# Fillers moved between the attention heads, a split copy, and reordered transposes in a four-layer Flamingo-style kernel

## The chip, the cores and the metric

The kernel runs on all 8 NeuronCores of one Trainium2 chip (two dies of four cores). Each core computes two of the 16 batch entries on its own, without exchanging anything. The metric is the time on the device, in microseconds (us), of the slowest core. In the text PE is TensorE, DVE is VectorE, ACT is ScalarE, POOL is GpSimd and SP is the queue from which all DMAs are issued.

## The reference

`x` is [16, 100, 256]: 16 entries of 100 tokens. `ctx` is [16, 361, 256]. Four layers follow each other, each of a gated cross-attention (16 heads) and a gated mixture of 8 experts:

```python
for L in range(4):
    x = x + tanh(g_xattn[L]) * attention_L(layernorm(x), ctx)
    x = x + tanh(g_ffn[L]) * experts_L(layernorm(x))

def attention(x, ctx):              # layers 1, 2, 3: 16 heads of 16
    q, k, v = x @ Wq + bq, ctx @ Wk + bk, ctx @ Wv + bv
    # layer 1: scores are abs(q k^T); layer 2: rope and rmsnorm on q and k ahead of the product
    return softmax(scores) @ v @ Wo + bo
```

Layer 0 has heads of 64 and masks. The mixtures of layers 0 and 1 take the top two of 8 experts by a gate; the mixture of layer 2 takes the experts and weights that are given with the inputs (`expert_indices`, `expert_weights`); the one of layer 3 is a top-1 router with a capacity of 12 tokens per expert.

## The kernel before

Each engine has its own program, written out by hand, and they meet through semaphores. Every product of PE that another engine reads is a "unit" with a name; `unit_order()` lists all units in the order in which PE fills them, and the n-th unit sits in bank n mod 6 of the PSUM tile `ring`, so a unit can only be filled when the unit six places before it has been emptied by its owner (ACT or DVE). Scores `s{L}.{hh}`, transposed weights `t{L}.{hh}`, queries `q{L}.{b}`, transposed activations `xT...` and the fillers are such units. A core's two entries `b` times 16 heads are 32 heads `hh` per layer.

**Attention (`attention(L)` on each engine).** PE makes the scores of three heads ahead (`AHEAD`), then per head: transpose the softmax weights of head `hh` (`turn_probs`), score of head `hh + 3`, every second head the product with the values (`mix`), and two idle products (`keep_busy(BUSY_HEAD)`). DVE takes the maximum of each score (L1540) and evicts the transposed weights (L1548); ACT makes the exponential (L1218), and in layer 1 the absolute value ahead of it (L1203). The idle products multiply the identity into an unused corner of the tile `wide`; nobody reads them.

**Queries.** For layers 1 to 3 each query is needed as three bf16 parts (high, middle, low) in eight slices, `Q_PART = (0, 0, 0, 1, 1, 1, 2, 2)`. This is a relay of two engines: ACT writes the high part into three slices in one instruction (`query_part`, L1397), DVE subtracts it (`query_rest`, L1691), ACT writes the middle part into three slices (L1397), and DVE writes the low part into two (`query_low`, L1702). Then PE transposes them in bf16 (`stack_queries`, L751), ACT and DVE evict one half each, and scores can start. For entry 0 the relay runs between two layers, in `after_mixture(L)`; for entry 1 within the attention, at heads 3, 4, 6, 7 (and the transposes at 8 and 9).

**Fillers.** The products that make the values of the next layer, `v{L}.0` to `v{L}.2`, and for layer 2 the normal keys `kn2.0` to `kn2.2`, are units that PE makes where it would otherwise wait; DVE adds a bias when it evicts them (`keep_filler`, L1509; the last value filler has two memsets, L1514, behind it). Before, `after_mixture(0)` has v1.0 and v1.1, the transposes of xn, v1.2, the queries, kn2.0 to kn2.2, 20 idle products, and the query stack. `after_mixture(1)` and `(2)` have v.0 and v.1, the transposes of xn, the queries, v.2, 20 idle products, and the stack. `attention(L)` starts with 20 idle products, then three scores, and 16 idle products.

**The keys of layer 2.** When kn2.2 has been evicted, POOL rotates the keys (`rotate_keys`, L2204 to L2220), ACT takes the inverse root of the sums at head 18 of layer 1 (`AT_KEYS`), POOL scales (L2227), and PE transposes them as `kt2` when attention 1 ends.

**Given experts.** At head 10 of layer 1 DVE also runs `pick_given()`: from the given indices and weights it makes masks and shares of 100 x 16 elements, in a chain where nearly every instruction waits for the one before it (`then` waits for the semaphore of the instruction itself).

**The last mixture (`mixture_with_slots`).** PE gathers the tokens (`taken`), transposes the slots in four units `sT.0` to `sT.3` (four transposes each), and goes through the eight experts with up3, the transposes hT, and down3; ACT makes the gelu and DVE evicts.

The functions as they are before:

## Time and profile before

| | |
|---|---|
| median of 3 runs | 538.99 us (538.16 to 539.82) |
| profiled execution | 538.59 us |
| its span on the slowest core (core 1) | 536.8 us |
| spans of the 8 cores | 526.0 to 536.8 us |
| mean granted clock of PE on core 1 | 0.912 of 2.4 GHz (0.912 to 0.939 over the cores) |
| busy on core 1: PE, DVE, ACT, POOL | 472.5, 320.2, 255.5, 85.5 us |

The span runs from the first to the last instruction of a core. Busy times say how much work an engine has, not whether it sets the end: for that the timelines of the stretches are read, where each row gives the start, the duration and in brackets how long the engine was idle before it and what released it.

### The profile page before, as it was taken

Reading aid. Unit: us, or ns where it says so; the run is one execution under the profiler, and the core shown is the slowest. Engines: PE = TensorE matmul, PEld = TensorE weight load, DVE = VectorE, ACT = ScalarE, POOL = GpSimd, SP = SyncE. Lnnn points to the kernel's source line nnn. Section 1 sums busy time; section 2 is a strip of 40 time slices with the busy share of each in tenths; the row PEclk is TensorE's granted clock in tenths of the full one; section 3 lists DMA queues with packets and bytes.
Section 4 is the critical chain, followed back from the end, with each engine's and each line's share of the span. In section 5 each row is a group of like instructions: output and inputs, shape, how many; then the busy total and the mean of one; then the engine's idle time right before and its main releaser. Section 6 shows DMA issues by size and latency. Waiting matters only on the chain.

```text
span 536.8 us, 11805 instructions; the slowest of 8 cores (526.0 to 536.8 us)
## 1 busy us (share of the span) xinstructions
PE 472.5 (88%) x4544; PEld 329.0 (61%) x4544; DVE 320.2 (60%) x862; ACT 255.5 (48%) x645; POOL 85.5 (16%) x70
## 2 busy tenths in 40 slices
PE   2979999979999997897889995998998998997695
PEld 2977787754443775775644575776554466775442
DVE  3668776535866457783468566665585545764522
ACT  4340454522666248484124415765554536774221
POOL 0310475006000048030060000023100000000000
PEclk9979999995999988687669997999998999999699
DMA  6550002496986930000009890005369999104040
GB/s 165 192 163 1 5 9 100 135 320 250 239 319 231 332 122 2 1 2 0 1 1 247 316 368 21 2 1 140 83 223 311 319 291 359 71 1 156 3 157 17
DMA packets 14171, 76.13 MB, mean 142 GB/s; under 512 B 3536, under 2 KB 4897, under 8 KB 9636
## 3 DMA queue, kind: packets, MB, share of 16 engines
q1 hardware_dynamic: 14116, 75.38, 43.2%
q8 instruction: 37, 0.61, 0.5%
q14 instruction: 18, 0.15, 0.1%
HBM read 66.30 MB, written 0.20 MB: 124 GB/s over the span
## 4 chain that ended last, share of the span: by engine, by line
PE 73%; DVE 10%; ACT 7%; DMA 4%; issue 4%; DVEq 1%; SPq 0%; ACTq 0%
PE ring L674 31%; PE ring L689 12%; PE wide L802 6%; PE wide L973 5%; PE ring L922 4%; PE wide L828 3%; DMA expert_weights<-in_experts 3%; PE ring L997 3%; PE wide L821 2%; ACT query_parts_or_active L1397 2%; PE ring L1102 1%; DVE queries_or_hidden L1548 1%; PE ring L973 1%; ACT weights L1218 1%; PE ring L751 1%
## 5 line engine op out<-in xcount | busy, mean ns | idle before, releaser
L689 PE MATMUL ring<-ident,weights 100*121 100x100 f32 x384 | 67.8, 288 | 11.3 <-ACT weights L1218 10.6
L689 PEld LDWEIGHTS ring<-ident,weights 100*121 100x121 f32 x384 | 56.4, 194 | 19.8 <-ACT weights L1218 15.5
L1165 ACT ACTIVATE queries_or_hidden<-ring 128x256 f32<-128x256 f32 (+4 forms) x83 | 36.5, 443 | 59.0 <-PE ring L674 40.1
L1548 DVE COPY queries_or_hidden<-ring 121x300 f32<-121x300 f32 x96 | 44.4, 464 | 32.9 <-PE ring L689 32.4
L1540 DVE TENSOR_REDUCE negmax<-ring 100x1 f32<-100x361 f32 x96 | 49.0, 524 | 12.6 <-PE ring L674 12.2
L1218 ACT ACTIVATE weights<-scores_kept,negmax 100x361 f32<-100x361 f32 x64 | 37.9, 593 | 36.5 <-DVE negmax L1537 32.8
L828 PE MATMUL wide<-ident 128*128 128x112 bf16 x424 | 43.6, 233 | 0.0
L1218 ACT ACTIVATE weights<-ring,negmax 100x361 f32<-100x361 f32 x64 | 35.9, 564 | 15.1 <-DVE negmax L1540 15.1
L802 PE MATMUL wide<-queries_or_hidden,values 121*32 121x100 f32 x576 | 37.1, 268 | 3.7 <-issue 2.3
L828 PEld LDWEIGHTS wide<-ident 128*128 128x128 bf16 x424 | 31.9, 110 | 10.4 <-issue 7.7
L674 PE MATMUL ring<-keys,queries_or_hidden 128*32 128x256 f32 (+1 forms) x272 | 36.0, 384 | 0.0
L2169 POOL TENSOR_TENSOR x<-x,bo 100x512 f32<-100x512 f32 x5 | 7.1, 1423 | 174.8 <-DVE xn L1504 155.7
L802 PEld LDWEIGHTS wide<-queries_or_hidden,values 121*32 121x32 f32 x576 | 25.7, 116 | 12.0 <-issue 6.1
L674 PE MATMUL ring<-expert_weights,queries_or_hidden 128*32 128x256 f32 x416 | 30.4, 413 | 3.0 <-DMA expert_weights<-in_experts 3.0
L674 PE MATMUL ring<-wide_values,queries_or_hidden 128*32 128x256 f32 (+1 forms) x320 | 29.2, 378 | 0.0
L689 PEld LDWEIGHTS ring<-ident,queries_or_hidden 128*128 128x128 f32 x96 | 10.4, 140 | 25.5 <-issue 20.3
L1998 DVE COPY queries_or_hidden<-ring 128x256 f32<-128x256 f32 (+1 forms) x50 | 18.3, 366 | 13.0 <-PE ring L689 12.5
L689 PE MATMUL ring<-ident,queries_or_hidden 128*128 128x128 f32 x96 | 23.4, 309 | 1.0 <-ACT queries_or_hidden L1165 0.5
L1923 DVE COPY wide_values<-expert_weights 128x512 f32 x42 | 21.3, 555 | 4.5 <-issue 4.5
L674 PE MATMUL ring<-ctx_high,wk_high 128*128 128x362 f32 x32 | 13.0, 407 | 12.2 <-DVE first_low L2107 9.9
L973 PE MATMUL wide<-expert_weights,queries_or_hidden 128*32 128x256 f32 x320 | 22.2, 386 | 0.0
L2191 POOL CAST key_parts<-scores_kept 128x1444 bf16<-128x1444 f32 x3 | 4.2, 1386 | 113.2 <-DVE query_parts_or_active L1882 71.5
(324 smaller groups left out, 990.8 us busy)
## 6 DMA issues: line engine op xcount, KB each, us to landing
expert_weights<-in_experts SPq DMA_DIRECT2D x17, 2048.0 KB, 12.4
expert_weights<-in_experts SPq DMA_DIRECT2D x8, 1536.0 KB, 15.7
keys<-key_parts SPq DMA_DIRECT2D x16, 361.0 KB, 7.4
wide_values<-key_parts SPq DMA_DIRECT2D x8, 361.0 KB, 7.1
matrices<-in_matrices SPq DMA_DIRECT2D x2, 1280.0 KB, 10.1
keys<-in_experts SPq DMA_DIRECT2D x1, 2048.0 KB, 20.4
expert_weights<-in_matrices SPq DMA_DIRECT2D x1, 1280.0 KB, 8.1
expert_weights<-in_wk SPq DMA_DIRECT2D x2, 512.0 KB, 7.3
```

The costliest lines, as they stand in the source:

```text
L674: op = pe.matmul(o, l, r, start=first, stop=last)
L689: op = pe.transpose(o, i, ident[0:rows, 0:rows])
L802: op = pe.matmul(out, v[:, b * KT + t, c0:c0 + w], M.probsT[:, hh % 4, t * S:(t + 1) * S], start=t == 0, stop=t == KT - 1)
L828: pe.matmul(M.wide[:, 1, 4 * S:], M.ident16[:, :], M.ident16[:, 0:512 - 4 * S], start=True, stop=True)
L922: op = pe.matmul(out, M.xn[:, b, k * 128:(k + 1) * 128], columns, start=b == 0 and (n > 0 or k == 0), stop=b == NB - 1, skip_group_check=n ...
L973: op = pe.matmul(out[g * GROUP:(g + 1) * GROUP, :], M.hidden_qT[:, i % 2, c, g * GROUP:(g + 1) * GROUP], w[:, c, :], start=c == 0 and (las ...
L1165: act.activation(dst, src, fn, **kw).then_inc(done.sem, done.one(name))
L1218: op = act.activation(M.probs[:, hh % 4, :], source, ACT.Exp, bias=M.negmax[:, hh:hh + 1], scale=scale, accum_out=M.total[:, hh:hh + 1])
L1540: dve.tensor_reduce(M.negmax[:, hh:hh + 1], source, AX.X, ALU.max, negate=True, apply_absolute_value=L == 1)\
L1548: dve.tensor_copy(M.probsT[:, hh % 4, :], bank(M, name)[0:KP, 0:KT * S]).then_inc(done.sem, done.one(name))
L1923: op = dve.tensor_copy(M.up_ring[L][:, d % 2, g, :, :].rearrange("p k h -> p (k h)"), M.weights[:, bass.ds(start, PIECE_UP)])
L1998: dve.tensor_copy(M.hidden_qT[:, (i - 1) % 2, 0:CHUNKS[L], :], bank(M, name)[:, 0:CHUNKS[L] * 128].rearrange("p (c s) -> p c s", c=CHUNKS[ ...
```

## The change

The copy of `query_part` is split: ACT writes the part into one slice, signals that one (DVE goes on from it), waits for its own write, and copies that slice into the other two; the stack transposes wait for the second copy through a new semaphore `q_copied`. Between the layers, one value filler stands ahead of the transposes of xn, the next behind the queries, and the last one behind the first three scores in place of the 16 idle products; the three kn2 fillers go into heads 2, 3 and 4 of layer 1. The 20 idle products ahead of the stack stay only between layers 1 and 2, those behind it become 6. The inverse root of the keys moves from head 18 to head 23. In the last mixture up3.0 comes ahead of the slot transposes, two units of which stand ahead of the first hT and two behind up3.1.

```diff
-AT_KEYS = 18
+AT_KEYS = 23
-EARLY = (3, 2, 2)
+TURN_KEYS_AT = {(1, 2 + n): f"kn2.{n}" for n in range(NB * KT // 2)}
+BUSY_STACK = 6
...
-    after_mixture = (v_units(1) + kn2, v_units(2), v_units(3), [])[L]
+    after_mixture = (v_units(1), v_units(2), v_units(3), [])[L]
...
     def stack_queries(L, b, half):
         pe.wait_ge(M.q_split["low"].sem, M.q_split["low"].at((L, b)))
+        pe.wait_ge(M.q_copied.sem, M.q_copied.at((L, b, 1)))
...
     # attention(L) of PE
-            keep_busy(BUSY_PHASE)
+            keep_busy(BUSY_STACK)
...
-            keep_busy(BUSY_FIRST)
+            filler(fillers(L - 1)[1][2][0])
...
+            if (L, hh) in TURN_KEYS_AT:
+                filler(TURN_KEYS_AT[L, hh])
...
     def after_mixture(L):
         fill_now = [n for n, _ in fillers(L)[1]]
-        for name in fill_now[:2]:
-            filler(name)
+        filler(fill_now[0])
         for b in range(NB):
             turn_xn(f"a{L + 1}", b)
-        for name in fill_now[2:EARLY[L]]:
-            filler(name)
         for b in range(NB):
             queries(L + 1, b)
-        for name in fill_now[EARLY[L]:]:
-            filler(name)
-        keep_busy(BUSY_PHASE)
+        filler(fill_now[1])
+        if L == 1:
+            keep_busy(BUSY_PHASE)
         for half in range(2):
             stack_queries(L + 1, 0, half)
...
     # mixture_with_slots of PE
         empty("taken")
         up3(0)
+        pe.wait_ge(M.all_slots_ready, 1)
+        for n in range(2):
+            turn_slots(n)
         for e in range(E):
             turn_hidden(e)
             if e + 1 < E:
                 up3(e + 1)
+            if e == 0:
+                for n in (2, 3):
+                    turn_slots(n)
...
     # query_part of ACT
-        act.activation(M.qparts[:, :, :, s[0]:s[-1] + 1],
-                       M.q.rearrange("p (h d) -> p h d", d=16)[:, heads, :].unsqueeze(3).broadcast_to([S, HEADS, 16, len(s)]),
-                       ACT.Copy).then_inc(after.sem, after.one((L, b)))
+        first = M.qparts[:, :, :, s[0]]
+        act.activation(first, M.q.rearrange("p (h d) -> p h d", d=16)[:, heads, :], ACT.Copy).then_inc(after.sem, after.one((L, b)))
+        act.wait_ge(after.sem, after.at((L, b)))
+        act.activation(M.qparts[:, :, :, s[1]:s[-1] + 1], first.unsqueeze(3).broadcast_to([S, HEADS, 16, len(s) - 1]), ACT.Copy)\
+            .then_inc(M.q_copied.sem, M.q_copied.one((L, b, which)))
...
     # attention(L) of DVE
+        else:
+            keep_filler(fillers(L - 1)[1][2][0])
...
             if hh + AHEAD < HEADS_ALL and L == 1:
                 largest(L, hh + AHEAD)
+            if (L, hh - 1) in TURN_KEYS_AT:
+                keep_filler(TURN_KEYS_AT[L, hh - 1])
             keep_probsT(L, hh)
```

The rest of the diff follows from these: the order of units, and the evictions of DVE in the same order (keep one filler, the queries, keep the next, the stack; in the last mixture the slots 0 and 1 ahead of the experts and 2 and 3 behind hT.0).

## Rows read from the trace of the kernel before

**Rows 1.** Page, part 4: the chain that ended last, by engine.

```profile
PE 73%; DVE 10%; ACT 7%; DMA 4%; issue 4%; DVEq 1%; SPq 0%; ACTq 0%
```

**Rows 2.** Timeline, layer 0 to 1: start, duration (us), engine, line, operation, [idle before, releaser].

```profile
182.21 0.41 DVE L1504 TENSOR_SCALAR xn<-x,mv,rstd 100x256 f32<-100x256 f32 x1 [0.30 <-ACT rstd L1229]
...
185.34 2.28 PE L674 MATMUL ring<-matrices,xnT 128*100 128x256 f32 x8
185.55 0.69 DVE L1509 TENSOR_TENSOR values<-ring,bv 121x512 f32<-121x512 f32 x1 [1.46 <-PE ring L674]
186.35 0.55 DVE L1514 MEMSET values<- 2x256 f32 x2
...
187.26 1.34 ACT L1397 ACTIVATE query_parts_or_active<-attended_or_weights 100x768 bf16<-100x768 f32 x1 [3.12 <-DVEq L1652]
187.44 6.47 PE L674 MATMUL ring<-expert_weights,ctxT 128*121 128x256 f32 x24
...
190.67 0.69 DVE L1702 TENSOR_TENSOR query_parts_or_active<-attended_or_weights,query_parts_or_active 100x512 bf16<-100x512 f32 x1 [1.08 <-ACT query_parts_or_active L1397]
...
194.89 0.99 PE L751 MATMUL ring<-ident,query_parts_or_active 100*128 100x100 bf16 x16
...
196.86 0.73 PE L674 MATMUL ring<-keys,queries_or_hidden 128*100 128x361 bf16 x3
```

**Rows 3.** Page, part 5: DVE per head, all heads; the mean duration in ns stands last before the idle time.

```profile
L1548 DVE COPY queries_or_hidden<-ring 121x300 f32<-121x300 f32 x96 | 44.4, 464 | 32.9 <-PE ring L689 32.4
L1540 DVE TENSOR_REDUCE negmax<-ring 100x1 f32<-100x361 f32 x96 | 49.0, 524 | 12.6 <-PE ring L674 12.2
```

**Rows 4.** Timeline of POOL: the rotation of the keys in layer 1.

```profile
195.15 1.81 POOL L2204 TENSOR_TENSOR wide_values<-wide_values 121x768 f32<-121x768 f32 x1 [11.11 <-DMA wide_values<-in_sin]
...
202.63 3.45 POOL L2213 TENSOR_TENSOR wide_values<-wide_values 121x1536 f32<-121x1536 f32 x1
206.16 3.02 POOL L2215 TENSOR_TENSOR wide_values<-wide_values 121x1536 f32<-121x1536 f32 x1
209.26 3.89 POOL L2219 TENSOR_TENSOR wide_values<-wide_values 121x768 f32<-121x768 f32 x3
```

**Rows 5.** Timeline of DVE, layer 1: query_rest of entry 1, and the end of pick_given.

```profile
205.28 1.28 DVE L1691 TENSOR_TENSOR attended_or_weights<-attended_or_weights,query_parts_or_active 100x256 f32<-100x256 f32 x1
...
218.59 0.23 DVE L1833 TENSOR_SCALAR pair_share_given<-given,tanh 100x2 f32<-100x2 f32 x1
```

**Rows 6.** Timeline of POOL and DVE near the start of the kernel.

```profile
22.76 2.38 POOL L2237 TENSOR_TENSOR first_low<-expert_weights,wv_high 128x1024 fp32r<-128x1024 f32 x1
22.78 2.38 DVE L2114 TENSOR_TENSOR query_on<-query_mask,any_key 100x2 f32<-100x2 uint8 x1
```

**Rows 7.** Timeline of POOL and DVE in the mixture of layer 1.

```profile
277.72 2.99 POOL L2194 TENSOR_TENSOR key_parts<-scores_kept,key_parts 128x1444 bf16<-128x1444 f32 x1
277.84 3.15 DVE L1923 COPY wide_values<-expert_weights 128x512 f32 x1
```

**Rows 8.** Groups of ACT by line and shape: count, then busy us and mean ns.

```profile
L1397 ACT ACTIVATE query_parts_or_active<-attended_or_weights 100x768 bf16<-100x768 f32 x12 | 16.1, 1345 | 10.4 <-DVEq L1652 4.6 <-DVE attended_or_weights L1691 4.5 <-DVE attended_or_weights L1683 1.3
L1184 ACT ACTIVATE attended_or_weights<-total 100x512 f32<-100x512 f32 x6 | 3.8, 630 | 7.6 <-DVE total L1557 7.6
```

**Rows 9.** Timelines, layer 1 to 2 (first row) and 2 to 3: stack, scores, maxima.

```profile
325.82 1.51 PE L751 MATMUL ring<-ident,query_parts_or_active 100*128 100x100 bf16 x16 [4.69 <-DVE query_parts_or_active L1702]
...
448.18 0.88 PE L751 MATMUL ring<-ident,query_parts_or_active 100*128 100x100 bf16 x16 [1.15 <-DVE query_parts_or_active L1702]
...
449.91 0.63 PE L674 MATMUL ring<-wide_values,queries_or_hidden 128*100 128x361 bf16 x3
...
452.53 0.96 DVE L1540 TENSOR_REDUCE negmax<-ring 100x1 f32<-100x361 f32 x2
```

**Rows 10.** Windows: length, busy us of PE, PEld, DVE, ACT, POOL, granted clock, DMA.

```profile
222.00:227.00 5.00, 5.00 (x38) 4.25 (x34) 2.86 (x10) 2.73 (x8) 0.00 (x0) 0.50 0.01 3
```

**Rows 11.** Timeline of PE in the last mixture: the sixteen slot transposes.

```profile
502.64 2.87 PE L689 MATMUL ring<-ident,slots_and_moved 100*128 100x100 f32 x16
```

More of the change, by code:

```diff
@@ L100, in fillers @@
 def fillers(L):
-    kn2 = [(f"kn2.{n}", "dve") for n in range(NB * KT // 2)]
     kt2 = [(f"kt2.{m}.{b}", "act") for m in range(KD) for b in range(NB)]
     after_attention = (k_units(1), kt2, [], [])[L]
-    after_mixture = (v_units(1) + kn2, v_units(2), v_units(3), [])[L]
+    after_mixture = (v_units(1), v_units(2), v_units(3), [])[L]
     return after_attention, after_mixture
@@ L178, in unit_order @@
         score = [(f"s{L}.{hh}", "dve" if L == 0 else "act") for hh in range(HEADS_ALL)]
-        U += score[:AHEAD] + ([(f"v0.{t}.{n}", "dve") for t, n in LAST_VALUES] if L == 0 else [])
+        U += score[:AHEAD] + (fillers(L - 1)[1][2:] if L else [(f"v0.{t}.{n}", "dve") for t, n in LAST_VALUES])
         for hh in range(HEADS_ALL):
@@ L196, in unit_order @@
         if L < 3:
-            U += [(f"y{L}.{b}", "dve") for b in range(NB)] + fill2[:2]
-            U += [(f"xT.a{L + 1}.{b}", "act") for b in range(NB)] + fill2[2:EARLY[L]]
-            U += [(f"q{L + 1}.{b}", "dve") for b in range(NB)] + fill2[EARLY[L]:] + stack_units(L + 1, 0)
-        else:
-            U += [("count", "dve"), ("taken", "act")] + [(f"sT.{n}", "dve") for n in range(4)]
-            U += [("up3.0", "act")]
+            U += [(f"y{L}.{b}", "dve") for b in range(NB)] + fill2[:1]
+            U += [(f"xT.a{L + 1}.{b}", "act") for b in range(NB)]
+            U += [(f"q{L + 1}.{b}", "dve") for b in range(NB)] + fill2[1:2] + stack_units(L + 1, 0)
+        else:
+            U += [("count", "dve"), ("taken", "act"), ("up3.0", "act")] + [(f"sT.{n}", "dve") for n in range(2)]
             for e in range(E):
-                U += [(f"hT.{e}", "dve")] + ([(f"up3.{e + 1}", "act")] if e + 1 < E else []) + [(f"dn.{e}", "dve")]
+                U += [(f"hT.{e}", "dve")] + ([(f"up3.{e + 1}", "act")] if e + 1 < E else [])
+                U += ([] if e else [(f"sT.{n}", "dve") for n in (2, 3)]) + [(f"dn.{e}", "dve")]
     return U
@@ L432, in place @@
     M.q_split = {n: steps(f"q_{n}", of_entry) for n in ("high", "rest", "middle", "low")}
+    M.q_copied = steps("q_copied", [(*n, which) for n in of_entry for which in range(2)])
     M.k_parts = steps("k_parts", ["1", "2", "3"])
@@ L1072, in mixture_with_slots, with turn_slots @@
                        for k in range(KD) for b in range(NB) for n, part in enumerate((M.xn_high, M.xn_low))])
-        pe.wait_ge(M.all_slots_ready, 1)
-        for n in range(4):
+        def turn_slots(n):
             b, half = divmod(n, 2)
@@ L2063, in mixture_with_slots, with keep_slots @@
         then(dve.tensor_scalar(gate, M.r_rows[:, 0, :], M.tanh[0:S, 7:8], None, ALU.mult))
-        for n in range(4):
+        def keep_slots(n):
             b, half = divmod(n, 2)
@@ L2069, in mixture_with_slots @@
                             bank(M, name)[:, 0:4 * S].rearrange("p (e t) -> p e t", e=4)).then_inc(done.sem, done.one(name))
+        for n in range(2):
+            keep_slots(n)
         for e in range(E):
@@ L2074, in mixture_with_slots @@
                 .then_inc(done.sem, done.one(name))
+            if e == 0:
+                for n in (2, 3):
+                    keep_slots(n)
             name = f"dn.{e}"
```

11 lines of the change are left out of this document (5 added, 6 removed).

## The prediction, made blind

> **What bounds the kernel now.** I read the cores first (the slowest, core 1, spans 536.8 us; all rows below are of it), then the chain that ended last, the timelines of the three stretches that the edits touch, the timeline of POOL, and last every DVE instruction that took far longer than its size asks for. The chain is mostly PE [rows 1], but the edits sit where PE is not the bound: between two layers PE waits for a relay of DVE and ACT on the queries. There the reader is to see who comes last ahead of the sixteen bf16 transposes of L751 (the query stack). From layer 0 to 1 the split of the queries runs from 187.26 to 191.36 (L1397 to L1702), but the transposes start at 194.89, because PE is still in the three kn2 products (6.47 us) and 20 idle products; the first score starts at 196.86 [rows 2]. From 1 to 2 and from 2 to 3 the transposes start at 325.82 and 448.18 right behind the relay [rows 9].
>
> **The new order from layer 0 to 1.** xn of entry 1 is ready at 182.62 [rows 2]. With one value filler ahead of the transposes of xn instead of two, and none between them and the queries, the query products can start at about 183.05 instead of 185.34, 2.3 earlier, and the split, which began 1.92 behind them at a lower clock, at about 184.8.
>
> **The split copy (ACT).** Before, one copy of 768 elements takes 1.34 us, four instructions in a row to the stack take 4.1 [rows 2, 8]. Now ACT writes 256, waits for itself, and writes 512 from them while DVE subtracts. Neither form is in the trace. A plain broadcast of 512 takes 0.63 [rows 8], so 0.42 for 256 and 0.83 for 768 by its slope of about 0.83 ns an element are my estimates from it; the row says 1.34, 0.5 more, and what part of an access pattern makes that 0.5 can't be read. Below: 0.42 and 0.63. Above: the 0.5 in each, 0.92 and 1.13. I take 0.5 and 0.85, nearer to the slope of the 1.34 row itself. Then the relay is 0.5 + 0.85 + 0.5 + 0.9 with DVE's work beside ACT's: 2.8 instead of 4.1 (2.2 and 4.2 by the bounds). Inside an attention, for entry 1, the two copies cost ACT about as much as the one, 0 to 0.2 more each with the wait; four of them lie on ACT's path in layers 2 and 3: +0.2.
>
> By the Trainium skill, "ScalarE: Activation LUTs", section "What ACT_TABLE_LOAD costs", a copy takes 186 ns and 0.833 ns an element, which gives 0.83 for 768 and would make the relay 2.2; the trace has 1.34 for it and does not agree.
>
> So the stack would start at about 187.6 (the second value filler, 185.0 to 187.0, fits ahead of it), and the first score 1.7 to 2.0 later, at 189.4 instead of 196.86: 7.5 earlier, 50 idle products fewer among it.
>
> **What is put into the heads.** A filler is 6.47 / 3 = 2.16 us of PE and 0.69 of DVE, the last value filler 0.55 more for its memsets [rows 2]. A head costs DVE 0.52 + 0.46 [rows 3], about 1 us, and PE about the same. PE: three scores 0.7, the last value filler to 192.3; DVE is behind it by 0.3 + 1.24 before it takes the maximum of head 3, on which ACT waits, so heads 0 to 2 end near 196.1. Then kn2.0, head 3 (1.4, with a mix), kn2.1, head 4 (0.9), kn2.2: 196.1 + 6.5 + 2.3 = 204.9. Much of the waiting of PE in heads 3 to 8 is hidden beneath the fillers. At head 10 DVE would arrive at about 213.2.
>
> **What waits for kn2.2.** POOL's rotation of the keys starts when DVE has kept kn2.2 and the sine table has landed (that came last before, and is no bound now). POOL began at 195.15, before the first score, and ended L2219 at 213.15, 18.0 us [rows 4]. Now DVE keeps it in head 5, behind one maximum: 204.9 + 0.3 + 0.52 + 0.69 = 206.4 (204.5 to 208). POOL then runs to about 225, with the last 0.4 us instruction and 0.3 that DVE takes from it. Before, DVE's chain for the given experts (pick_given, head 10) ended at 218.82 [rows 5], over 5 us behind POOL's last instruction. Now it begins near 213.2, in the middle of POOL's rotation.
>
> And there the two engines exclude each other. L1691, with two inputs from SBUF, began at 205.28 beneath L2213, which ended at 206.08, and ended 0.48 behind that; its duration is 1.28 [rows 4, 5]. Size is no matter: a tensor_tensor of 2 elements a partition took 2.38 us, as long as POOL's L2237 that had begun 0.02 before it [rows 6]. And POOL is back before the next one: a copy of 0.55 that began at 277.84 took 3.15, through the whole of L2194, though the copy ahead of it had just been let through [rows 7]. So one such instruction passes per instruction of POOL.
>
> The Trainium skill says it as a rule, "SBUF — State Buffer", section "Who interferes with whom": the port pair that VectorE and GpSimd share is locked for a whole instruction, also for a VectorE instruction with two SBUF inputs; the trace agrees (2.38 us for 2 elements).
>
> pick_given is a chain of two-input instructions, each waiting for the one before (L1823 twice, L1825, L1826, L1827, L1830, L1831, then two scalings, L1833). From 213.2 they meet the end of the second pair of L2210, then L2213 (3.45), L2215 (3.02), the three of L2219 (3.89) and L2220: six or seven gates for seven steps. The chain ends with POOL, near 225.0, instead of 218.82: +6.2. Queued behind it on DVE are the maximum of head 14 and the eviction of head 11; ACT waits for the one, PE for both, and has at most three heads in hand. That the heads begin 7.5 us earlier buys nothing here: POOL's end decides. query_low at head 7 meets L2210 too, but ends long before. The moved inverse root (head 23 instead of 18) lies behind POOL's sum of squares (225) on ACT, and the 12 products of POOL behind it (1536 elements, 3 to 4 us by L2215) have the 8 heads that are left, 8 us or more: hidden, as before.
>
> **Clock.** PE is at its lower level (0.50, 1.2 GHz) in this stage before too [rows 10], behind gaps of PE. The longer gap ends in the same way, cold behind head 13. I take 1.0 off for one stretch less at 0.50, 0 to 2.5. Layer 1: +5.2 (+3 to +7.5).
>
> **Layers 2 and 3.** By the same steps the queries are filled 1.0 earlier and the relay is shorter: the stack starts near 323.5 instead of 325.82 (DVE's own rotation is now in the way) and near 446.0 instead of 448.18 [rows 9]. But the last value filler, before hidden in the relay, now comes behind the first scores in place of 16 idle products (0.9): PE 1.8 to 2.2, and DVE 1.24 ahead of the maximum of head 3. Layer 3: that maximum came at 452.53, 2.6 behind the first score [rows 9]; now 0.7 + 1.9 + 0.2 + 1.24 + 0.5 = 4.5 behind a score that starts at 447.65: 452.1, only 0.4 earlier. Layer 2 gains 0.6 likewise (0.3 lost to 1.2 gained; the stack there runs at the low clock). With the 0.2 of ACT: -0.8 for both (-2.2 to +0.5).
>
> **The end.** 16 transposes take 2.87 us, at the low clock, between "taken" and up3.0 [rows 11]. They hid ACT's eviction of "taken" (512 wide, as the 0.63 of [rows 8]). Now PE waits 0.9 for that, half of them (1.43) hide ACT's gelu of up3.0 (256 wide, 0.4 by the slope), on which it waited before, and the other half may run at the full clock, 0.6 less: +0.4 and -0.4, I take 0 (-0.6 to +0.9).
>
> **Sum.** +5.2 - 0.8 + 0 = +4.4. The profiled execution took 538.59 (its span 536.8 and 1.8 around it), 0.4 below the median of 538.99, within the spread of the runs: 538.6 + 4.4 = **543.0**. Its own range is 540.5 to 546.5.
>
> **Rivals.**
> *The heads' gain is kept (faster).* If POOL let small instructions through, or POOL's rotation were over by head 10, pick_given would end at 213.2 + 2 (ten steps of about 0.2, as its last one [rows 5]) = 215.2, 3.6 earlier than before, and one cold stretch would go (1.5): 538.6 - 3.6 - 1.5 - 0.8 = 532.7. Against it stands the 2.38 us for 2 elements [rows 6], and 18 us of POOL against some 7 between head 5 and head 10. It decides as soon as fewer than two of POOL's 3 us instructions are met.
> *Half the gates.* If two steps pass per gate, since they are so short, pick_given needs four gates, and ends near 222: 540.2, about no change. For it: the steps are tiny. Against: the copy of [rows 7].
> *The clock pays.* If the denser start keeps PE at the full clock through the stage, up to 4 more come off: 538. The row of 0.50 [rows 10] came behind gaps, and the gap now is longer.
> *The split does nothing* (upper bounds): the stacks come 1.4 later; layer 1 does not notice, layers 2 and 3 lose 2.5: 545.5. I count it within the forecast's range.
>
> **Chances.** Forecast 0.60, kept gain 0.16, half the gates 0.14, clock 0.10. A measurement of this kernel can tell about 0.3% (1.6 us). Slower by more 0.60, within it 0.17 (half the gates and part of the clock case), faster 0.23. Faster takes the kept gain and the better part of the clock case. The range 534.0 to 546.5 reaches nearly to the kept gain and leaves out most of it (0.13) and small tails.
>
> **What would show it.** Right: POOL's L2204 starts near 206 instead of 195; L1825 to L1831 take 1 to 3.5 us each, each ending with an instruction of POOL; PE has a gap of 7 us or more behind head 11 or 12; first score near 189.4; the maximum of head 3 in layer 3 hardly earlier. Wrong: pick_given within 3 us, or POOL done before it; a copy of 256 near 0.9; a granted clock of 1 from 205 to 230. The sum fails most easily at POOL's start (each head or filler later moves the end as much) and at how many of pick_given's steps must stop.

## The result

The changed kernel takes 556.5 us (median of 4 runs, 553.2 to 558.5), the kernel before, run beside it, 538.9 us: a ratio of 1.033, 95% interval 1.031 to 1.036, or 17.6 us slower. The forecast was 543.0 us in a range of 534.0 to 546.5. The sign was right and the size was not: 4.4 us were forecast.

The page of the changed kernel is that of core 0 (span 556.6 us). Its part 4, by engine, and the granted clock in 40 slices, against [rows 1]:

```profile
PE 70%; DVE 13%; ACT 7%; issue 4%; DMA 4%; DVEq 1%; ACTq 0%; SPq 0%
PEclk9989999959999898596589977799999897799599
```

DVE has 3 points more of the chain. The 17th digit (223 to 237 us) is a 5 and there are 5s and 6s behind it. The page of the kernel before has 6 to 8 in digits 17 to 21, so a low clock there isn't new; new are the 7s in digits 24, 26, 34 and 35, in the stretches of layers 2 and 3. A reader should ask what PE did ahead of each.

To see where the time went I cut each core's trace at three events that both kernels have: the start of xn of entry 1 (the last input of the queries), the last maximum of the 32 heads, and the last instruction of DVE. Medians over the eight cores, in us:

| stretch | before | changed | difference |
|---|---|---|---|
| layer 1: xn to last maximum | 61.5 | 67.4 | +5.9 |
| layer 2: the same | 56.5 | 61.7 | +5.2 |
| layer 3: the same | 45.6 | 51.4 | +5.8 |
| behind the last maximum of layer 3 | 47.1 | 48.6 | +1.5 |

The four add up to 18.4, a little more than the whole 17.6 us; medians of cores need not sum, and the profiled execution was 1.9 us above the median of the changed kernel. I forecast +5.2, -0.8 for the second and third row together, and 0. So layer 1 costs about what was forecast, and the loss that I missed, 11.0 us against a forecast gain of 0.8, sits in the heads of layers 2 and 3. There the cores of one execution differ: 60.3 to 63.7 in layer 2 and 49.3 to 53.6 in layer 3, where the kernel before has 56.0 to 56.6 and 45.6 on every core.

**Layer 0 to 1.** Timeline of core 1 of the changed kernel (the core of rows 2 to 11; start, duration, engine, line, operation). L1406 writes the first slot, L1408 the copies:

```profile
178.13 0.41 DVE L1514 TENSOR_SCALAR xn<-x,mv,rstd 100x256 f32<-100x256 f32 x1 [0.30 <-ACT rstd L1237]
...
178.82 1.89 PE L676 MATMUL ring<-matrices,xnT 128*100 128x256 f32 x8
...
180.41 1.35 ACT L1406 ACTIVATE query_parts_or_active<-attended_or_weights 100x256 bf16<-100x256 f32 x1 [1.04 <-DVEq L1666]
...
181.79 1.34 ACT L1408 ACTIVATE query_parts_or_active<-query_parts_or_active 100x512 bf16<-100x512 bf16 x1
...
182.88 1.38 ACT L1406 ACTIVATE query_parts_or_active<-attended_or_weights 100x256 bf16<-100x256 f32 x1
184.29 0.68 ACT L1408 ACTIVATE query_parts_or_active<-query_parts_or_active 100x512 bf16<-100x512 bf16 x1
...
185.08 0.87 PE L754 MATMUL ring<-ident,query_parts_or_active 100*128 100x100 bf16 x16 [2.63 <-DVE query_parts_or_active L1716]
...
186.66 1.11 PE L676 MATMUL ring<-keys,queries_or_hidden 128*100 128x361 bf16 x3 [0.42 <-ACT queries_or_hidden L1173]
```

Here xn came 4.08 us earlier than in [rows 2], ahead of every edit (the median over the cores is the same in both kernels), so events are compared from it. The query products start 0.69 behind xn (3.13 before, 0.84 forecast) and the first score 8.53 (14.65 before, 7.2 forecast). The start gained 6.1 of the forecast 7.5 us on this core, and 4.7 in the median of the cores, as core 1 had the latest start before. What is missing is in the copies: 256 values take as long as 768 did [rows 8], and the relay is 4.6 us, longer than the old 4.1 and not 2.8.

**The collision.** Timelines of POOL and DVE, same core:

```profile
202.61 1.81 POOL L2223 TENSOR_TENSOR wide_values<-wide_values 121x768 f32<-121x768 f32 x1 [22.66 <-DVE wide_values L1519]
...
210.58 3.44 POOL L2232 TENSOR_TENSOR wide_values<-wide_values 121x1536 f32<-121x1536 f32 x1
214.10 2.77 POOL L2234 TENSOR_TENSOR wide_values<-wide_values 121x1536 f32<-121x1536 f32 x1
216.95 3.55 POOL L2238 TENSOR_TENSOR wide_values<-wide_values 121x768 f32<-121x768 f32 x3
220.58 0.38 POOL L2239 TENSOR_TENSOR inv_k<-wide_values 121x96 f32<-121x96 f32 x1
```

```profile
209.53 1.00 DVE L1835 CAST chosen_f<-chosen 100x4 f32<-100x4 int32 x1
210.56 3.49 DVE L1837 TENSOR_TENSOR pair_pick_given<-expert,chosen_f 100x16 f32<-100x16 f32 x2
214.09 0.17 DVE L1839 TENSOR_TENSOR pair_both_given<-pair_pick_given 100x16 f32<-100x16 f32 x1
214.30 2.61 DVE L1840 TENSOR_TENSOR pair_pick_given<-pair_pick_given,pair_both_given 100x16 f32<-100x16 f32 x1
216.94 0.17 DVE L1841 TENSOR_TENSOR pair_both_given<-pair_pick_given 100x16 f32<-100x16 f32 x1
217.03 0.16 DVE L1843 TENSOR_REDUCE pair_share_given<-pair_both_given 100x2 f32<-100x16 f32 x1
217.22 1.57 DVE L1844 TENSOR_TENSOR pair_share_given<-pair_share_given,given 100x2 f32<-100x2 f32 x1
218.83 0.16 DVE L1845 TENSOR_TENSOR pair_share_given<-pair_share_given,given 100x2 f32<-100x2 f32 x1
219.03 0.84 DVE L1847 TENSOR_SCALAR pair_share_given<-pair_share_given,tanh 100x2 f32<-100x2 f32 x1
```

Five of the eleven steps start while POOL runs and end with POOL's instruction: 210.56 + 3.49 = 214.05 and 210.58 + 3.44 = 214.02; 214.30 + 2.61 and 214.10 + 2.77 meet as well. Five steps pass in 0.16 to 0.22 us, each begun in a hole of POOL or just ahead of its next instruction (L1839, L1841, L1845, the first of the two of L1837 and the last of L1847), and the reduction L1843, with one input, passes beneath L2238. So one step waits for each instruction of POOL and about one more passes, and the chain takes 10.5 us on each of the eight cores, where it took 1.95 before. Windows of the core from 211 (length, busy us of PE, PEld, DVE, ACT, POOL, granted clock, DMA):

```profile
211.00:216.00 5.00, 0.29 (x4) 0.05 (x1) 4.93 (x3) 0.00 (x0) 4.92 (x2) 0.75 0.00 0
216.00:221.00 5.00, 0.00 (x0) 0.00 (x0) 4.83 (x10) 0.40 (x2) 4.65 (x5) 0.50 0.00 0
221.00:226.00 5.00, 4.31 (x30) 3.83 (x30) 2.67 (x6) 3.53 (x12) 0.00 (x0) 0.50 0.00 0
```

PE does nothing for nearly 10 us and then works at 0.50, 1.2 GHz.

**Layer 3.** Timeline of the same core, where [rows 9] have the maximum of head 3 at 452.53, 2.62 behind the first score:

```profile
453.40 1.11 PE L676 MATMUL ring<-wide_values,queries_or_hidden 128*100 128x361 bf16 x3 [0.15 <-issue]
...
454.30 2.64 PE L676 MATMUL ring<-matrices,ctxT 128*121 128x256 f32 x8
...
458.58 0.95 DVE L1550 TENSOR_REDUCE negmax<-ring 100x1 f32<-100x361 f32 x2
...
459.67 1.33 ACT L1406 ACTIVATE query_parts_or_active<-attended_or_weights 100x256 bf16<-100x256 f32 x1
...
461.03 1.33 ACT L1408 ACTIVATE query_parts_or_active<-query_parts_or_active 100x512 bf16<-100x512 bf16 x1
462.12 0.50 ACT L1173 ACTIVATE queries_or_hidden<-ring 121x300 f32<-121x300 f32 x1
...
462.71 1.22 PE L805 MATMUL wide<-queries_or_hidden,values 121*32 121x100 f32 x12 [2.18 <-issue]
...
464.02 0.89 PE L691 MATMUL ring<-ident,weights 100*121 100x100 f32 x3
```

The value filler puts the maximum of head 3 at 5.2 behind the first score. Then ACT makes the two copies of entry 1's high part for 2.7 us ahead of the eviction and the exponentials that PE waits for (gap 2.18), and the same three transposes that took 0.52 take 0.89. The granted clock, windows of 10 us:

```profile
450.00:460.00 10.00, 7.12 (x52) 5.87 (x53) 6.19 (x14) 5.07 (x12) 0.00 (x0) 0.83 0.98 322
460.00:470.00 10.00, 7.78 (x52) 5.83 (x52) 3.75 (x8) 8.07 (x18) 0.00 (x0) 0.63 0.10 35
```

It was 1.00 in both windows before. In windows of 2 us on this core the low clock comes twice: 0.50 behind the gap of 2.63 us ahead of the query stack (1.15 before [rows 9]), back at 1.00 from 457 to 461, and 0.50 again from 463 to 473, behind the gap of 2.18. All eight cores have the gap of 2.18 in layer 3 and one of 2.86 in the heads of layer 2, but the low clock behind them lasts for different times. In layer 2 four cores have it for some 7 us and take 60.3 to 60.4, the other four for some 14 us and take 62.9 to 63.7. In layer 3 core 6, which has no low clock behind the stack, takes 49.3, and core 3, which has the longest, 53.6.

### The profile page after: what moved, and what is told of

The parts are those of the page before. It is cut to its first block, busy times and chain, and to the rows that moved or that the text cites. A ratio compares the mean times of both kernels' runs of the same rounds, so it can differ in the third digit from the quotient of the medians.

```text
span 556.6 us, 11558 instructions; the slowest of 8 cores (547.5 to 556.6 us)
## 1 busy us (share of the span) xinstructions
PE 474.7 (85%) x4414; PEld 327.7 (59%) x4414; DVE 326.2 (59%) x862; ACT 267.9 (48%) x657; POOL 85.5 (15%) x70
## 4 chain that ended last, share of the span: by engine, by line
PE 70%; DVE 13%; ACT 7%; issue 4%; DMA 4%; DVEq 1%; ACTq 0%; SPq 0%
PE ring L676 29%; PE ring L691 13%; PE wide L805 7%; PE wide L978 5%; DMA expert_weights<-in_experts 3%; PE wide L831 3%; PE ring L927 3%; PE wide L824 2%; PE ring L1002 2%; ACT query_parts_or_active L1406 2%; PE ring L978 1%; PE ring L1104 1%; DVE queries_or_hidden L1558 1%; DMA expert_weights<-in_wk 1%; DVE stats L1501 1%
## 5 line engine op out<-in xcount | busy, mean ns | idle before, releaser
L691 PE MATMUL ring<-ident,weights 100*121 100x100 f32 x384 | 70.6, 297 | 19.1 <-ACT weights L1226 18.7
L691 PEld LDWEIGHTS ring<-ident,weights 100*121 100x121 f32 x384 | 59.7, 204 | 26.7 <-ACT weights L1226 22.1
L805 PE MATMUL wide<-queries_or_hidden,values 121*32 121x100 f32 x576 | 40.1, 283 | 6.4 <-issue 5.0
L831 PE MATMUL wide<-ident 128*128 128x112 bf16 x294 | 37.6, 247 | 0.0
L805 PEld LDWEIGHTS wide<-queries_or_hidden,values 121*32 121x32 f32 x576 | 27.9, 123 | 15.5 <-issue 9.8
L831 PEld LDWEIGHTS wide<-ident 128*128 128x128 bf16 x294 | 25.5, 118 | 11.0 <-issue 9.3
L676 PE MATMUL ring<-wide_values,queries_or_hidden 128*32 128x256 f32 (+1 forms) x320 | 30.6, 383 | 0.2 <-issue 0.2
L1211 ACT ACTIVATE scores_kept<-ring 100x361 f32<-100x361 f32 x32 | 15.0, 470 | 21.8 <-DVE negmax L1550 21.5
L1937 DVE COPY wide_values<-expert_weights 128x512 f32 x42 | 22.7, 587 | 4.4 <-issue 4.4
```

The source lines that it names most:

```text
L676: op = pe.matmul(o, l, r, start=first, stop=last)
L691: op = pe.transpose(o, i, ident[0:rows, 0:rows])
L805: op = pe.matmul(out, v[:, b * KT + t, c0:c0 + w], M.probsT[:, hh % 4, t * S:(t + 1) * S], start=t == 0, stop=t == KT - 1)
L831: pe.matmul(M.wide[:, 1, 4 * S:], M.ident16[:, :], M.ident16[:, 0:512 - 4 * S], start=True, stop=True)
L1937: op = dve.tensor_copy(M.up_ring[L][:, d % 2, g, :, :].rearrange("p k h -> p (k h)"), M.weights[:, bass.ds(start, PIECE_UP)])
```

## The experiments

Each edit was run alone on the kernel before, then undone in the changed one. In the tables, d1, d2, d3 are the differences of the three attention stretches of the table above to the kernel before (medians of the eight cores, one profile), and "end" that behind the last maximum. In d1 less than 1 us says nothing: the kernel before has 59.9 to 63.2 over its cores. Ratios are to the kernel before on the same chip, whose median was 536.6, 535.8 and 537.4 us in the three sets of four; since this differs from the 538.9 of the first comparison, ratios are compared and not times.

| kernel | ratio (95%) | d1 | d2 | d3 | end |
|---|---|---|---|---|---|
| changed | 1.033 (1.031 to 1.036) | +5.9 | +5.2 | +5.8 | +1.5 |
| split copies alone | 1.018 (1.014 to 1.022) | +0.9 | +3.4 | +3.4 | 0 |
| fewer idle products alone | 1.006 (1.001 to 1.010) | -1.1 | +0.4 | +1.8 | +0.2 |
| kn2 in the heads alone | 1.016 (1.009 to 1.023) | +6.3 | 0 | 0 | 0 |
| late value filler alone | 1.005 (1.003 to 1.008) | -1.6 | +1.7 | +0.2 | -0.1 |
| late slot transposes alone | 1.002 (0.999 to 1.005) | -0.3 | 0 | 0 | +1.3 |
| changed, one copy per part | 1.021 (1.015 to 1.026) | +5.5 | +0.9 | +1.6 | +0.6 |
| split copies of entry 0 alone | 1.003 (0.999 to 1.007) | -0.9 | +0.6 | +0.5 | 0 |
| aligned pairs | 0.996 (0.991 to 1.001) | -0.9 | -1.2 | -1.9 | +0.4 |
| kn2 in heads, choice at head 4 | 1.010 (1.006 to 1.014) | +0.9 | 0 | 0 | -0.1 |
| changed, pairs, choice at head 4 | 0.993 (0.989 to 0.998) | -2.3 | -1.8 | -1.7 | +0.4 |
| mixed version 1 | 0.993 (0.989 to 0.996) | -1.6 | -1.2 | -1.9 | -0.1 |
| mixed version 2 | 0.992 (0.988 to 0.996) | -1.8 | -1.8 | -1.9 | +0.4 |

**The split copies alone.**

```
-        act.activation(M.qparts[:, :, :, s[0]:s[-1] + 1], <q, each value three times>, ACT.Copy)
+        act.activation(first, <q>, ACT.Copy)          # first = M.qparts[:, :, :, s[0]]
+        act.activation(M.qparts[:, :, :, s[1]:s[-1] + 1], <first, each value twice>, ACT.Copy)
```

> The kernel before with only the split copies of the query parts (first slot, then the copies of it). In the changed kernel's trace the heads of layers 2 and 3 took 46.5 and 42.6 us on core 1 against 41.1 and 35.4 before, with the granted clock at 0.6 to 0.85 for some 20 us in each. Theory 1 (the missing idle products let the clock fall): this kernel keeps them all, so only the longer copies count, 1.35 + 1.34 on ACT instead of 1.35: +0.5 per transition and up to 1.3 per layer in the heads, in all +1.5 to +4 us, granted clock 1 in the heads of layer 3. Theory 2 (the copies stand ahead of the exponentials and open the gaps behind which the clock falls): +8 to +13 us, clock below 0.9 in those heads. My prediction's step (first copy 0.5, second 0.85): -1 to -2 us.

Measured: 1.018, +9.6 us. My prediction's step and theory 1 fall, theory 2 stands. ACT's rows by shape, all twelve of each on core 1:

```profile
L1447 ACT ACTIVATE query_parts_or_active<-attended_or_weights 100x256 bf16<-100x256 f32 x12 | 16.3, 1356 | 9.7 <-DVEq L1708 4.6 <-DVE attended_or_weights L1747 3.9 <-DVE attended_or_weights L1739 1.3
L1449 ACT ACTIVATE query_parts_or_active<-query_parts_or_active 100x512 bf16<-100x512 bf16 x12 | 12.1, 1010 | 0.4
```

The 1010 is a mean of two kinds: 1.34 for the copies of the high part (slots 1 and 2, two bytes off a multiple of four), 0.66 for those of the middle part (slots 4 and 5, on it). The timeline of layer 3 (core 4), with all idle products in place, shows the same picture as in the changed kernel:

```profile
458.25 1.34 ACT L1447 ACTIVATE query_parts_or_active<-attended_or_weights 100x256 bf16<-100x256 f32 x1 [0.96 <-DVE attended_or_weights L1747]
...
459.62 0.65 ACT L1449 ACTIVATE query_parts_or_active<-query_parts_or_active 100x512 bf16<-100x512 bf16 x1
460.18 0.54 ACT L1252 ACTIVATE weights<-ring,negmax 100x361 f32<-100x361 f32 x1
...
460.86 0.64 PE L700 MATMUL ring<-ident,weights 100*121 100x100 f32 x3 [1.92 <-ACT weights L1252]
...
463.04 0.89 PE L700 MATMUL ring<-ident,weights 100*121 100x100 f32 x3
```

**The fewer idle products alone.**

```
-        keep_busy(BUSY_PHASE)            # attention, L > 0
+        keep_busy(BUSY_STACK)            # 6 instead of 20
-            keep_busy(BUSY_FIRST)
-        keep_busy(BUSY_PHASE)            # after_mixture
+        if L == 1:
+            keep_busy(BUSY_PHASE)
```

> The kernel before with only the idle products changed as in the changed kernel: 6 instead of 20 ahead of the stack, none behind the first three scores, none in the transitions 0 to 1 and 2 to 3. Theory 1 (missing idle products): +8 to +13 us, most of it in the heads of layers 2 and 3 at a granted clock of 0.6 to 0.85. Theory 2 (split copies): within 2 us of before, clock 1 in those heads.

Measured: 1.006, +3 us, of which 1.8 in layer 3 and 0.4 in layer 2. Theory 1 had the mechanism and a third of its size. The first 10 us of layer 3's heads (core 3) ran at 0.68, with PE never long idle in them; the gap is ahead of them, 2.1 us before the query stack, where the kernel before has 1.15 [rows 9] and a clock of 1.00 on every core:

```profile
446.00:456.00 10.00, 9.58 (x80) 7.31 (x79) 5.89 (x12) 7.64 (x21) 0.00 (x0) 0.68 0.61 203
456.00:466.00 10.00, 10.00 (x131) 8.03 (x130) 7.18 (x18) 7.79 (x25) 0.00 (x0) 1.00 0.01 2
```

**kn2 in the heads alone.**

```
-    after_mixture = (v_units(1) + kn2, v_units(2), v_units(3), [])[L]
+    after_mixture = (v_units(1), v_units(2), v_units(3), [])[L]
-AT_KEYS = 18
+AT_KEYS = 23
+TURN_KEYS_AT = {(1, 2 + n): f"kn2.{n}" for n in range(NB * KT // 2)}     # and its three uses
```

> The kernel before with only the three products kn2 moved into heads 2 to 4 of layer 1 and the keys' root to head 23. The prediction's mechanism: POOL's rotation begins some 8 to 15 us later and stands across the choice of the given experts, whose steps then take 8 to 11 us instead of 2; the first score comes 6 us earlier: together +2 to +5 us. If the collision accounts for all of layer 1 in the changed kernel (first score 5 earlier, heads 10.4 longer, median of the cores), +4 to +6. Rival (DVE and POOL do not exclude each other here, the steps were late for the cold clock): -4 us.

Measured: 1.016, +8.4 us, more than either theory gave but with a wide interval (4.8 to 12.1 us) that reaches down to both; its stretch of layer 1 is 6.3 longer and the other stretches are as before. The rival falls. The choice takes 10.5 us on all eight cores, and DVE's steps on core 1 are those of the changed kernel to a hundredth or two:

```profile
208.27 3.49 DVE L1879 TENSOR_TENSOR pair_pick_given<-expert,chosen_f 100x16 f32<-100x16 f32 x2
211.80 0.17 DVE L1881 TENSOR_TENSOR pair_both_given<-pair_pick_given 100x16 f32<-100x16 f32 x1
212.01 2.61 DVE L1882 TENSOR_TENSOR pair_pick_given<-pair_pick_given,pair_both_given 100x16 f32<-100x16 f32 x1
```

**The late value filler alone.**

```
-            U += [(f"y{L}.{b}", "dve") for b in range(NB)] + fill2[:2]
+            U += [(f"y{L}.{b}", "dve") for b in range(NB)] + fill2[:1]
...
-            keep_busy(BUSY_FIRST)
+            filler(fillers(L - 1)[1][2][0])           # the last value filler
+            keep_busy(BUSY_FIRST)
```

> The kernel before with only the value fillers reordered: one ahead of the transposes of xn, one behind the queries, the last behind the first three scores, with the 16 idle products behind it. Theories 1 and 2: -1 to +2 us, clock 1 behind it. Theory 3 (the filler itself delays the first transposes of the heads, 5 us in the changed kernel's layer 3 against 3.5 at the stack, and so brings the clock down): +4 to +8 us.

Measured: 1.005, +2.8 us (1.4 to 4.3), between what the theories gave. Layer 1 gains 1.6, layer 3 loses nothing (0.2), and layer 2 loses 1.7 in the median. So theory 3 is wrong for layer 3, where the filler was put down for most. In layer 2 the median hides two cores, 1 and 7, that lose 6 us: behind the same gap of 1.5 us as on the others the clock stays low for some 14 us instead of 3 to 7. They are the two longest cores of the execution (539.1 and 538.1 us, the others 528.9 to 534.7), so in layer 2 theory 3 holds on the cores that set the time.

**One copy per part, in the changed kernel.**

```
-        act.activation(first, <q>, ACT.Copy)
-        act.activation(M.qparts[:, :, :, s[1]:s[-1] + 1], <first, each value twice>, ACT.Copy)
+        act.activation(M.qparts[:, :, :, s[0]:s[-1] + 1], <q, each value three times>, ACT.Copy)
```

> The changed kernel with the one copy of 768 per part back (1.35 us on ACT instead of 1.35 + 1.34 or 0.69), all else as changed. The split alone cost the kernel before 9.6 us (3 in the heads of each of layers 2 and 3). If the parts add up: about 9 us faster than the changed kernel, ratio to before 1.015. If the clock is lost by the idle products anyway and the copies only fill the hole: within 3 us of the changed kernel, ratio 1.03.

Measured: 1.021, some 7 us (1.2%) less than the changed kernel against 9 expected; by the two intervals 3 to 10. d2 falls from +5.2 to +0.9 and d3 from +5.8 to +1.6: by these profiles 8.5 of the 11.0 us are the copies. That is rather too much, as the profiled execution of the changed kernel was 1.9 us above its median and the one here 2.1 below.

**Split copies of entry 0 alone.**

```
-        if SPLIT == "one":
+        if SPLIT == "one" or b:          # entry 1 keeps its one copy of 768
```

> The kernel before with the split copies only for entry 0 (the one in the transitions); entry 1, whose copies stand among the exponentials of heads 3 and 6 on ACT, keeps its one copy of 768. If the 9.6 us of the split are ACT's longer copies in the heads and the clock behind the gap: heads of layers 2 and 3 back at 41.7 and 35.9 us, and the kernel 1 to 3 us slower than before. If they come from the relay in the transitions: 6 us or more slower.

Measured: 1.003 (0.999 to 1.007), no difference that shows. The relay in the transition costs 0.5 to 0.6 in layers 2 and 3 (d2, d3), and the heads are back. The place of the 9.6 us is ACT's queue in heads 3 to 7, where entry 1's copies stand ahead of exponentials.

**Aligned pairs.** The eight products of a stack in another order, so that no copy writes a single value or a shifted pair:

```
-Q_PART = (0, 0, 0, 1, 1, 1, 2, 2)
-K_PART = (0, 1, 2, 0, 1, 2, 0, 1)
+Q_PART = (0, 0, 1, 1, 2, 2, 0, 1)
+K_PART = (0, 1, 0, 1, 0, 1, 2, 2)
...
+            act.activation(M.qparts[:, :, :, 2 * which:2 * which + 2], <q, each value twice>, ACT.Copy)
+            if which:
+                act.activation(M.qparts[:, :, :, 6:8], M.qparts[:, :, :, 0:3:2], ACT.Copy)
```

> The kernel before with another order of the eight products of a stack (parts of the queries 0 0 1 1 2 2 0 1, of the keys 0 1 0 1 0 1 2 2), so that ACT writes each part as aligned pairs (512 values) and both third copies in one of 512. If a copy's time goes by the number of its writes of up to four aligned bytes' worth (256 single values 1.35 us, 512 in aligned pairs 0.69, 512 in pairs two bytes off 1.34, all in the split kernel's trace): 0.69 per copy, 2.1 on ACT per entry instead of 2.7, relay of a transition 2.8 instead of 4.1: 2 to 4 us faster than before. If it goes by the number of values or by the kind of source: 1.0 to 1.35 per copy, 3 to 4 on ACT per entry, 4 us slower or more.

Measured: 0.996 (0.991 to 1.001), by time no difference that is shown; the three stretches are 0.9, 1.2 and 1.9 shorter. The copies (core of the longest span):

```profile
L1437 ACT ACTIVATE query_parts_or_active<-attended_or_weights 100x512 bf16<-100x512 f32 x12 | 8.0, 664 | 12.5 <-DVE attended_or_weights L1756 6.6 <-DVEq L1717 4.6 <-DVE attended_or_weights L1748 1.3
L1442 ACT ACTIVATE query_parts_or_active<-query_parts_or_active 100x512 bf16<-100x512 bf16 x6 | 4.1, 682 | 0.2
```

512 values in 0.66 to 0.68 us, from f32 and from bf16, where 256 took 1.36. And the relay of layer 2 to 3 (core 0), from the first copy to the stack, 2.9 us (437.23 to 440.09) where the kernel before had 4.2 (444.01 to the stack at 448.18 [rows 9]):

```profile
437.23 0.67 ACT L1437 ACTIVATE query_parts_or_active<-attended_or_weights 100x512 bf16<-100x512 f32 x1 [1.50 <-DVEq L1717]
...
438.59 0.66 ACT L1437 ACTIVATE query_parts_or_active<-attended_or_weights 100x512 bf16<-100x512 f32 x1 [0.69 <-DVE attended_or_weights L1756]
...
439.28 0.70 ACT L1442 ACTIVATE query_parts_or_active<-query_parts_or_active 100x512 bf16<-100x512 bf16 x1
...
440.09 0.87 PE L764 MATMUL ring<-ident,query_parts_or_active 100*128 100x100 bf16 x16
```

**kn2 in the heads, choice at head 4.**

```
-AT_PICK, AT_COUNT, AT_COUNTED, AT_PLACE = 10, 14, 14, 12
+AT_PICK, AT_COUNT, AT_COUNTED, AT_PLACE = 4, 14, 14, 12
```

> The kernel with kn2 in the heads (8.4 us of time slower in its run than before, 8.3 longer in the heads of layer 1), and the choice of the given experts at head 4 instead of 10, ahead of the start of POOL's rotation. If the collision of DVE's small steps with POOL is the cause: the steps take 2 us together and the kernel is within 2 us of before or up to 4 faster. If the longer layer comes from kn2's products in the heads or from the later rotation and root themselves: still 6 us or more slower than before.

Measured: 1.010 (1.006 to 1.014), between the two. The choice now ends ahead of POOL's start and takes 1.95 us on every core; d1 falls from +6.3 to +0.9, so the collision of the choice is worth 5.4 us of this stretch. By time it is some 3 us, and the intervals of the two kernels overlap. What is left collides too: in head 15 other small steps of DVE now fall into the rotation (core 0; L1918 ends at 217.40, POOL's L2278 at 217.32, and L1920 at 219.22, the first instruction of POOL's L2282 at 219.20):

```profile
215.92 1.48 DVE L1918 TENSOR_TENSOR pair_table<-pair_over_given,before 100x64 f32<-100x64 f32 x1
217.43 0.22 DVE L1919 TENSOR_REDUCE pair_first_given<-pair_table 100x8 f32<-100x64 f32 x1
217.69 1.54 DVE L1920 TENSOR_TENSOR pair_end_given<-pair_first_given,pair_over_given 100x8 f32<-100x8 f32 x1
```

That the whole kernel is 5 us slower with a stretch only 0.9 longer is in part the base: the profile of the kernel before is from the first comparison, where it took 538.9 us and not 535.8, and its xn of layer 1 came at 178.5 against 176.2 here (medians). The rest stays open.

**The late slot transposes alone.**

```
-            U += [("count", "dve"), ("taken", "act")] + [(f"sT.{n}", "dve") for n in range(4)]
-            U += [("up3.0", "act")]
+            U += [("count", "dve"), ("taken", "act"), ("up3.0", "act")] + [(f"sT.{n}", "dve") for n in range(2)]
...
+            if e == 0:
+                for n in (2, 3):
+                    turn_slots(n)
```

> The kernel before with only the last mixture reordered (up3.0 ahead of the slot transposes, half of them behind up3.1). The prediction took 0 (-0.6 to +0.9). The changed kernel's stretch behind the heads of layer 3 is 48.5 us against 47.1 (medians of the cores): if the reordering does it, +1.4 us; if it is the clock behind the other edits, 0.

Measured: 1.002 (0.999 to 1.005). The stretch behind the heads has a median of 48.3 us (47.3 to 48.7) against 47.1: +1.3, near the +1.5 of the changed kernel. By time alone it can't be told from nothing.

**The changed kernel with both repairs.** Aligned pairs and the choice at head 4, all else as changed:

```
-Q_PART = (0, 0, 0, 1, 1, 1, 2, 2)      AT_PICK = 10
+Q_PART = (0, 0, 1, 1, 2, 2, 0, 1)      AT_PICK = 4
```

> The changed kernel whole, with two repairs: aligned pairs for the query parts, and the choice of the given experts at head 4. By the parts measured alone against before (value filler +2.7, idle products +2.4, kn2 with the choice at head 4 +2.9, slots +1.0, pairs -2.8, means over the cores): +3 to +7 us, ratio 1.006 to 1.013. If the split and the collision were all of the loss: ratio 0.995 or below.

Measured: 0.993 (0.989 to 0.998), 3.6 us faster than before; my sum of parts (1.006 to 1.013) was wrong and the time is where the other reading put it. That isn't proof that the split and the collision were all of the loss, as the pairs don't only take the split back but shorten the kernel before as well. In layer 3 the low clock has gone with the gaps, although the idle products are missing: PE's gaps are 1.25 us at most where the changed kernel has 2.63 and 2.18, and the clock is 1.00 on all eight cores. In layer 2 a gap of 3.4 us ahead of the stack is left, with the low clock behind it, and on six of the cores the clock falls once more behind the first heads; on two of these it stays low longest, and they take 59.1 us against 54.6 to 55.8 on the others. Windows of layer 3 on core 0:

```profile
440.00:450.00 10.00, 8.45 (x77) 6.71 (x77) 7.58 (x18) 6.04 (x20) 0.00 (x0) 1.00 0.99 327
450.00:460.00 10.00, 8.86 (x115) 7.19 (x115) 6.67 (x15) 8.40 (x27) 0.00 (x0) 1.00 0.19 70
```

**Two mixed versions.** Version 1 is the kernel before with these, version 2 the same without the kn2 and AT_PICK part:

```
+Q_PART = (0, 0, 1, 1, 2, 2, 0, 1)      # as above, with its copies
+TURN_KEYS_AT = {(1, 2 + n): f"kn2.{n}" for n in range(NB * KT // 2)}, AT_KEYS = 23, AT_PICK = 4
+    if L == 0:                          # late value filler, fewer idle products: 0 to 1 alone
```

> The kernel before with aligned pairs, kn2 in the heads with the choice at head 4, and the late value filler and the fewer idle products in the transition from 0 to 1 alone, where its first score came 5 us earlier; layers 2 and 3 stay as before. First score 5 to 6 earlier, heads of layer 1 3 to 5 longer, relays 1.3 shorter twice: 2 to 5 us faster than before. If the rotation of POOL still costs the heads what the start gained: within 1 us of the pairs alone (-2.8) or slower.

Version 2:

> As the one before, but with kn2 left in the transition from 0 to 1 and the choice at head 10, so that POOL's rotation begins and ends as before. The relay ahead of the stack is then covered by kn2 and the idle products no longer stand behind it: first score 1 to 2 earlier, heads of layer 1 longer by up to 1 (the value filler), relays shorter: 2 to 5 us faster than before. If the missing idle products let the clock fall here: no faster than before.

Measured: 0.993 (0.989 to 0.996) and 0.992 (0.988 to 0.996). Both beat both kernels, by 4 us against the kernel before, as the repaired change does; the three can't be told apart, nor from the pairs alone (0.996, 0.991 to 1.001). That moving fillers gains anything beyond the pairs isn't shown.

## Why the prediction was wrong

By its own steps:

- **The new order from layer 0 to 1**: the query products came 0.69 behind xn, forecast 0.84. Right.
- **The split**: wrong, and this is the step that failed. I took 0.5 for the copy of 256 and 0.85 for that of 512, near a third and two thirds of the old copy's 1.34, so a price per value, with upper bounds of 0.92 and 1.13. The slope of 0.83 ns per value behind these bounds can't be read from one row of 512 contiguous f32 values [rows 8]; no run shows it for a strided write. Measured 1.35, and 1.34 or 0.66. The relay grew from 4.1 to 4.6 instead of shrinking to 2.8; it lies outside my bounds of 2.2 and 4.2 too, which by my own terms should have been 2.4 and 3.9; the first score came 6.1 earlier instead of 7.5.
- **Fillers and POOL's start**: forecast 24.2 us behind xn for kn2.2 kept, measured 24.5 for POOL's start. Right.
- **The choice and POOL**: forecast end of the rotation 42.8 behind xn, measured 42.8; end of the choice 5.3 later than before on core 1, forecast 6.2. The layer cost +5.9 against +5.2. The lock and the time are right, with the excursion of the clock to 0.50 that follows. The count is not: I had one step pass per instruction of POOL, six or seven gates for seven steps. Two steps went by per instruction, as the rival "half the gates" said. The end came near the forecast all the same, as the five instructions that were met include the two longest and the chain has eleven steps; that agreement is in part luck. The times of the rivals "kept gain", "half the gates" (no change) and "clock pays" (538, which by its own 4 us off should have been 539) did not come about.
- **Layers 2 and 3**: forecast -0.8 together, measured +11.0. The term "ACT +0.2 for entry 1's split copies" is the mis-sized one: its copies take 4.7 us per entry instead of 2.7, so +2.0 in each of the two layers, stand ahead of exponentials, open gaps of 2.2 to 2.9 us on PE, and the clock falls behind them. Going back to one copy takes 8.5 of the 11.0 away. The other 2.5 are left with the late filler and the missing idle products (+0.9 and +1.6). The rival "the split does nothing" had the direction, and I counted it within the forecast, but it put the loss of these layers at 2.5. I had priced the removal of idle products in these layers at nothing, though the clock was my own rival in layer 1; alone it costs 2.2 in the two stretches.
- **The end**: forecast 0 (-0.6 to +0.9), stretch measured +1.5 in the changed kernel, +1.3 alone. A small miss; up3.1 runs at the low clock now (1.94 us where it was 1.07 before).

The upper bound of the copies was the thing to doubt. The nearest rows of ACT differed from the new copy in how the destination lies, not in size, and the row of the old copy itself held the warning: 768 values in 1.35 us where 512 contiguous ones took 0.63 [rows 8]. It could be read as 1.75 ns per value or as 5.3 ns per group of three, and only the second gives no gain for fewer values. I took neither as a bound. With 1.35 for each copy it would have given a relay no shorter than before, and up to 2.7 more of ACT in the heads that turn entry 1.

What stays open: how much of the 8.5 is ACT's queue and how much the low clock behind it. No run separates them, but the cores of the changed kernel, with the same gaps and copies, differ by 4.4 us in layer 3 and 3.4 in layer 2 with the time at the low clock, so the clock is no small part. Open too is why it lasts longer on some cores than on others, and whether the missing idle products would cost anything with the pairs but without the late value filler, which was not run. The parts alone sum to 4.6% and the whole is 3.3%: a likely reason, not shown, is that copies, filler and idle products lose the same stretches of clock, which can be lost once.

## What to carry to other kernels

An instruction cut to a third of its values is not cut in time unless the row that prices it writes memory in the same pattern; when a write is strided, price it per group and leave "as long as before" as a bound. Ask of every copy added to a queue what stands behind it there: the same copy cost nothing in the transition (1.003) and, by the difference to the whole split (1.018), some 8 us among the exponentials. And when a transfer of work moves a long POOL stretch, move DVE's chains of small steps ahead of it; here that one number was worth 5.4 us of a stage, and some 3 us of the kernel. Last, look at all cores of an execution and not at one or at the median: with the late filler the low clock of layer 2 lasted 3 to 7 us on six of them and 14 on the two that were longest.

## What the runs showed of the hardware

- ACT writing bf16 groups at a stride of 16 bytes (256 groups per partition): one value per group 1.35 us, three 1.35, an aligned pair 0.66 to 0.70, a pair two bytes off 1.34. The time goes by the alignment, not by the number of values. The Trainium skill, SBUF — State Buffer (Specifications), gives lines of 16 bytes that need at least two hits each for full bandwidth; the rows agree for one value against an aligned pair, but the shifted pair and the three values have two and three hits in their line too and take twice as long, so here the measurement decides.
- DVE steps of 2 to 16 values per partition waited out whole instructions of POOL, up to 3.4 us for work of 0.17. The Trainium skill, SBUF — State Buffer (SBUF: two separate sides), states that a DVE operation in a two-port mode or with two SBUF inputs, and a POOL operation, hold their shared ports by an exclusive lock for the whole instruction; these rows agree, down to steps of 2 values. The cast of 4 values with one input (L1835) took 1.00 us too, and ended where POOL's instruction did; the reduction of 16 values with one input (L1843) took 0.16 beneath POOL.
- Behind a gap of 2.18 us on PE in layer 3 of the changed kernel all eight cores fell to a granted clock of 0.50, for some 3 us on core 5 and 14 on core 3. With gaps of at most 1.25 us (the changed kernel with both repairs) the same stretch stayed at 1.00 on all cores, without the idle products.
